# Delta-rule steps: decay rows loaded from ScalarE's queue, first and second join moved into chunk seven, wide join ahead of the last output

### Which function is being tuned?

```python
q, k, v = split(silu(causal_conv4(hidden @ W_qkv)))      # per channel, 4 taps
q, k = l2norm(q) * A ** -0.5, l2norm(k)
beta, g = sigmoid(hidden @ W_b), -exp(A_log) * softplus(hidden @ W_a + dt_bias)
decay = tril(exp(cumsum(g)[:, None] - cumsum(g)[None, :]))   # within a chunk
T = inverse(I + strict_tril((k * beta) @ k.T * decay))       # per chunk and head
for each chunk:                                              # state S carries on
    v_new = T @ (v * beta) - (T @ (k * beta * exp(cumsum(g)))) @ S
    out = exp(cumsum(g)) * (q @ S) + tril(q @ k.T * decay) @ v_new
    S = S * exp(g_total) + (k * exp(g_total - cumsum(g))).T @ v_new
y = rmsnorm(out * silu(hidden @ W_z)) @ W_out
```

### Which lines change?

The load of the decay rows into G is issued by ScalarE in chunk 4, behind the square of the keys, no longer by the sync queue; that square stands ahead of the start of the third convolution stage. In chunk 6 (the seventh) the first join stands between the last two pieces of the fourth convolution stage, and the second join at the end of that chunk, where the first join was; ScalarE's and VectorE's copies move with them. The first half of the wide join stands ahead of the last chunk's output. One turn of the keys moves from chunk 5 to the end of chunk 4, and the last tap of the first convolution stage from chunk 1 to chunk 2, behind the chunk's `rest`. The list of spare banks follows the new order.

```diff
-                 + only(scan, "z5") + only(conv, "nk") + only(follow, "kt0", "kt1") + only(scan, "z6", "z7")
-                 + only(follow, "x32") + only(scan, "yt0", "yt1") + only(follow, "y32") + only(scan, "o0", "o1"))
+                 + only(scan, "z5") + only(follow, "kt0") + only(conv, "nk") + only(follow, "kt1") + only(scan, "z6")
+                 + only(follow, "x32") + only(scan, "z7") + only(follow, "y32") + only(scan, "yt0", "yt1", "o0", "o1"))
...
 sync queue
-                if conv:
-                    if follow:
-                        sp.wait_ge(PT_ready, z["PT_ready"] + 2)
-                    sp.dma_start(t.G[:, :, :, :].rearrange("p c r l -> p c (r l)"),
-                                 a.rows[0, b, :, bass.ds(R * hc, R), :].rearrange("c r l -> c (r l)").partition_broadcast(P)
-                                 ).then_inc(rows_in, 16)
...
 TensorE, within a chunk c
-                    if follow and c == 7:
-                        out = take("y32")
...
                     if scan:
                         inverse(c)
                         queries(c)
...
                     if conv and c in (2, 4, 6):
-                        for i in (0, 1) if c == 2 else (2, 3):
-                            piece(c // 2, i)
+                        piece(c // 2, 0 if c == 2 else 2)
+                    if follow and c == 6:
+                        out = take("x32")
+                        pe.wait_ge(turned, z["turned"] + 1)
+                        since(pe, PT_ready, z["PT_ready"] + 2)
...
+                    if conv and c in (2, 4, 6):
+                        piece(c // 2, 1 if c == 2 else 3)
...
                     if follow and c == 5:
-                        for i in range(2):
-                            turn(f"kt{i}", [cut(key(o), 4 * i + j) for j in range(4)])
+                        turn("kt1", [cut(key(o), 4 + j) for j in range(4)])
+                    if follow and c == 7:
...
+                        pe.wait_ge(y_moved, z["y_moved"] + 1)
+                        pe.wait_ge(t_moved, z["t_moved"] + 1)
+                        for u in range(8):
+                            mm = x64(banks[5], u)
+                        mm.then_inc(joined, 1)
                     if scan:
                         if c < NC - 1:
                             state(c)
...
+                    if follow and c == 4:
+                        turn("kt0", [cut(key(o), j) for j in range(4)])
...
                     if follow and c == 6:
-                        out = take("x32")
-                        pe.wait_ge(turned, z["turned"] + 1)
-                        since(pe, PT_ready, z["PT_ready"] + 2)
+                        out = take("y32")
+                        pe.wait_ge(x_moved, z["x_moved"] + 1)
+                        moved(pe, "x32")
...
 ScalarE
                     if conv and c == 4:
+                        if past:
+                            act.wait_ge(spare_ready, at["po1"] + 1)
+                        if follow:
+                            act.wait_ge(spare_ready, at["nq"] + 1)
+                            act.wait_ge(PT_ready, z["PT_ready"] + 2)
+                        act.wait_ge(key_done, z["key_done"] + 1)
+                        act.activation(t.yq[:, :], t.ck[:, :], ACT.Square).then_inc(key_squared, 1)
+                        act.dma_start(t.G[:, :, :, :].rearrange("p c r l -> p c (r l)"),
+                                      a.rows[0, b, :, bass.ds(R * hc, R), :].rearrange("c r l -> c (r l)").partition_broadcast(P)
+                                      ).then_inc(rows_in, 16)
                         begin(2)
+                    if follow and c == 6:
+                        act.wait_ge(spare_ready, at["x32"] + 1)
...
 VectorE
                     if scan:
                         take_keys(c)
+                    if conv and c == 2:
+                        tap(0, 3)
...
-                    if follow and c == 7:
-                        dve.wait_ge(spare_ready, at["y32"] + 1)
...
                         gate_y(c)
                     if conv and c in (1, 3):
                         tap(c // 2, 2)
-                        tap(c // 2, 3)
+                    if conv and c == 3:
+                        tap(1, 3)
+                    if follow and c == 6:
+                        dve.wait_ge(spare_ready, at["y32"] + 1)
```

More of the change, by code:

```diff
@@ L1283, in _ @@
                     if conv and c in (2, 4, 6):
-                        for i in (0, 1) if c == 2 else (2, 3):
-                            piece(c // 2, i)
+                        piece(c // 2, 0 if c == 2 else 2)
[3 more added lines that the diff above has]
+                        since(pe, PT_ready, z["PT_ready"] + 2)
+                        for u in range(U):
+                            to = slice(u * S32, (u + 1) * S32)
+                            pe.matmul(banks[5][32:64, to], units(t.E[:, :, :, :])[0:32, u, 32:64], t.Tc[0:32, u, 0:S32],
+                                      start=True, stop=True)
+                            mm = pe.matmul(out[96:128, to], units(t.E[:, :, :, :])[64:96, u, 96:128], t.Tc[64:96, u, 0:S32],
+                                           start=True, stop=True)
+                        mm.then_inc(spare_ready, 1)
+                    if conv and c in (2, 4, 6):
+                        piece(c // 2, 1 if c == 2 else 3)
                     if past and c == 3:
@@ L1288, in _, with x64, t64 @@
                     if follow and c == 5:
-                        for i in range(2):
-                            turn(f"kt{i}", [cut(key(o), 4 * i + j) for j in range(4)])
+                        turn("kt1", [cut(key(o), 4 + j) for j in range(4)])
+                    if follow and c == 7:
+                        lo, hi = slice(0, 64), slice(64, 128)
+                        def x64(bank, u):
+                            return pe.matmul(bank[hi, u % 8 * 64:(u % 8 + 1) * 64], units(t.E[:, :, :, :])[lo, u, hi],
+                                             t.Tc[lo, u, :], start=True, stop=True)
+                        def t64(bank, u):
+                            return pe.matmul(bank[lo, u % 8 * 64:(u % 8 + 1) * 64], t.X64[hi, u, :], TT(o)[hi, u, hi],
+                                             start=True, stop=True)
+                        pe.wait_ge(y_moved, z["y_moved"] + 1)
[3 more added lines that the diff above has]
+                        mm.then_inc(joined, 1)
                     if scan:
@@ L1311, in _ @@
                     if follow and c == 6:
-                        out = take("x32")
-                        pe.wait_ge(turned, z["turned"] + 1)
-                        since(pe, PT_ready, z["PT_ready"] + 2)
+                        out = take("y32")
+                        pe.wait_ge(x_moved, z["x_moved"] + 1)
+                        moved(pe, "x32")
                         for u in range(U):
                             to = slice(u * S32, (u + 1) * S32)
-                            pe.matmul(banks[5][32:64, to], units(t.E[:, :, :, :])[0:32, u, 32:64], t.Tc[0:32, u, 0:S32],
-                                      start=True, stop=True)
-                            mm = pe.matmul(out[96:128, to], units(t.E[:, :, :, :])[64:96, u, 96:128], t.Tc[64:96, u, 0:S32],
-                                           start=True, stop=True)
+                            pe.matmul(banks[5][32:64, to], t.TTc[32:64, u, :], t.X32[32:64, u, :], start=True, stop=True)
+                            pe.matmul(out[64:96, to], t.X32[96:128, u, :], t.TTc[96:128, u, :], start=True, stop=True)
+                            mm = pe.matmul(banks[5][0:32, to], t.X32[32:64, u, :], t.TTc[32:64, u, :], start=True, stop=True)
                         mm.then_inc(spare_ready, 1)
@@ L1402, in scale_news, with move_k @@
                     act.activation(t.Un[:, c % 2, :], pair(banks[3]), ACT.Copy).then_inc(news_moved, 1)
+                def move_k(i):
+                    act.wait_ge(spare_ready, at[f"kt{i}"] + 1)
+                    act.activation(K(o)[:, 4 * i:4 * i + 4, :].rearrange("p c a -> p (c a)"), spare(f"kt{i}")[:, :],
+                                   ACT.Copy).then_inc(given(f"kt{i}"), 1)
                 def begin(s):
@@ L1449, in _ @@
                     if conv and c == 4:
-                        begin(2)
+                        if past:
[8 more added lines that the diff above has]
+                                      ).then_inc(rows_in, 16)
+                        begin(2)
+                    if follow and c == 6:
+                        act.wait_ge(spare_ready, at["x32"] + 1)
+                        for rows, bank in ((slice(32, 64), banks[5]), (slice(96, 128), spare("x32"))):
+                            act.activation(t.X32[rows, :, :], bank[rows, :].rearrange("p (u i) -> p u i", i=S32),
+                                           ACT.Copy).then_inc(x_moved if rows.start == 32 else given("x32"), 1)
                     if conv and c == 6:
@@ L1456, in _ @@
                     if follow and c == 5:
```

(12 more changed lines are left out.)

### What does the profiler show before the change?

One profiled execution on the slowest core, in us unless ns is written; L12 is line 12 of the kernel. 1 busy time (PEld: TensorE's weight loads), 2 busy tenths in 40 slices (PEclk: granted clock), 3 DMA queues, 4 the chain that ended last, 5 costly groups with the idle time before them and its releaser, 6 DMA issues. The chain is left out here.

```text
span 3290.1 us, 51641 instructions
## 1 busy us (share of the span) xinstructions
PE 2764.6 (84%) x18582; PEld 1937.1 (59%) x18590; DVE 1925.4 (59%) x3979; ACT 1350.8 (41%) x2539; POOL 1440.9 (44%) x3255
## 2 busy tenths in 40 slices
PE   5677584678899989899999899999989989988497
PEld 2444262356666666666666666666666666666243
DVE  5455444455666666666666666666666666664413
ACT  4233132244444544444444445444444444542111
POOL 0110030355555555555555555555655565554100
PEclk9788796789888999999999999999989998999799
DMA  1110000333332333333333323333233333231000
GB/s 47 34 33 22 27 1 19 49 67 56 61 62 53 58 52 69 59 63 52 69 58 67 63 52 59 55 73 55 62 54 69 57 68 59 52 69 26 27 0 26
DMA packets 377461, 165.00 MB, mean 50 GB/s; under 512 B 278016, under 2 KB 360832, under 8 KB 376704
## 3 DMA queue, kind: packets, MB, share of 16 engines
q1 hardware_dynamic: 377216, 161.80, 26.2%
HBM read 134.75 MB, written 19.66 MB: 47 GB/s over the span
## 5 line engine op out<-in xcount | busy, mean ns | idle before, releaser
L1138 PE MATMUL psum<-x,d_w 128*128 128x512 f32 x1024 | 499.2, 612 | 43.1 <-DVE d_cv L1538 23.3
L1091 POOL TENSOR_TENSOR d_inv<-d_inv,d_prod 128x126 f32<-128x126 f32 (+22 forms) x992 | 364.4, 367 | 77.7
L1087 POOL TENSOR_TENSOR d_prod<-d_inv,d_blk 128x126 f32<-128x126 f32 (+22 forms) x992 | 349.3, 352 | 109.4 <-DMA d_blk<-blocks 34.2
L1399 ACT ACTIVATE d_Und<-psum,d_sc 128x128 f32<-128x128 f32 x448 | 139.8, 364 | 489.8 <-PE psum L1188 489.8
L1138 PEld LDWEIGHTS psum<-x,d_w 128*128 128x128 f32 x1024 | 188.1, 196 | 198.3 <-issue 146.5
L1147 PE MATMUL psum<-d_wz,x 128*128 128x256 f32 x1024 | 271.3, 388 | 0.0
L1582 DVE SCALAR_TENSOR_TENSOR d_rest<-psum,d_mine,d_V 128x128 f32<-128x128 f32 x448 | 135.6, 344 | 210.3 <-PE psum L1246 210.3
L1538 DVE SCALAR_TENSOR_TENSOR d_cv<-psum,d_taps,d_cv 128x1023 f32<-128x1023 f32 (+2 forms) x192 | 243.3, 1267 | 20.1 <-ACT d_cv L1407 18.8
L1594 DVE SCALAR_TENSOR_TENSOR d_S<-d_S,d_mine,psum 128x128 f32<-128x128 f32 x384 | 116.4, 345 | 235.0 <-PE psum L1202 234.0
L1178 PE MATMUL psum<-d_yq,d_wo 128*128 128x512 f32 x520 | 250.8, 616 | 0.8 <-ACT d_yq L1385 0.8
L1188 PE MATMUL psum<-d_rest,d_TT 128*128 128x128 f32 x896 | 160.9, 305 | 59.9 <-DVE d_rest L1582 59.9
(11 more groups left out here) (295 smaller groups left out, 6239.7 us busy)
## 6 DMA issues: line engine op xcount, KB each, us to landing
d_G<-rows SPq DMA_DIRECT2D x32, 1024.0 KB, 13.9
d_qe<-rows SPq DMA_DIRECT2D x32, 1024.0 KB, 12.8
d_blk<-blocks SPq DMA_DIRECT2D x64, 256.0 KB, 4.0
d_w<-in_w_heads SPq DMA_DIRECT2D x17, 512.0 KB, 3.7
d_inv<-seed SPq DMA_DIRECT2D x32, 256.0 KB, 2.6
blocks<-d_E SPq DMA_DIRECT2D x128, 64.0 KB, 2.1
solved<-d_inv SPq DMA_DIRECT2D x64, 128.0 KB, 7.4
d_TTc<-solved SPq DMA_DIRECT2D x128, 64.0 KB, 2.3
```

The source lines that it names most:

```text
L1087: pool.tensor_tensor(prod, T[:, 0:m, j:j + 1].to_broadcast([P, m, w]), mid(A[:, j, j + 1:], m), ALU.mult).then_inc(solve_step, 1)
L1091: pool.tensor_tensor(T[:, 0:m, j + 1:], T[:, 0:m, j + 1:], prod, ALU.add).then_inc(solve_step, 1)
L1138: mm = pe.matmul(wide[:, j * W:(j + 1) * W], t.w[:, kt, w * P:(w + 1) * P], x[:, kt, b * L + j * W:b * L + (j + 1) * W], start=kt == 0, st ...
L1399: ins = act.activation(t.Und[:, c % 2, r * P:(r + 1) * P], banks[3][:, r * P:(r + 1) * P], ACT.Copy, scale=sc(b)[:, 2, c, r:r + 1])
```

### What were the times without the change?

| What | Value |
|---|---|
| Time, median of 3 runs | 3322.95 us (3311.07 to 3324.41) |
| Time of the profiled execution | 3291.86 us |
| Its span | 3290.1 us |
| Mean granted TensorE clock | 0.897 |
| Busy: TensorE matmul, VectorE, GpSimd, ScalarE | 84%, 59%, 44%, 41% |
| Load of the decay rows, issue to landing, median | 13.9 us (1024 KB) |
| Store of the solution to `solved`, each of two | 7.4 us (128 KB) |
| Store of the blocks, each of four | 2.1 us (64 KB) |
| Reload of the solution, each of eight | 2.3 us (64 KB) |

### Faster or slower?

Slower: a run takes 6.9% more time than it did.

The changed kernel takes 3549.37 us (median of 4 runs, 3540.37 to 3555.02) against 3322.14 us: a ratio of 1.0692, with a 95% interval of 1.0665 to 1.0718. It is 227 us slower. The profiled execution's span is 3553.3 us, with a mean granted TensorE clock of 0.863 (0.897 before).

What follows compares the result with a forecast made beforehand. The prediction took each step of about 74.6 us as bound by the triangular-solve loop, not a full TensorE. 3 to 4 us back less about 2.3 us added gave about 1.2 us a step, 37 us over 30 steps: 3285 us, range 3210 to 3395.

Steps and rivals of the forecast that it cites:

- Step one: Return of the solved blocks: with the rows on ScalarE's queue, 3 to 4 of 8.3 us a step come back.
- the wait of 8.3 us: Sync queue: time from issuing the solution's store, behind the decay rows, to issuing its reload.
- Step two: TensorE from first join to step's end: 2.7 us of work moves behind the join, charged at about 2.3 us.
- work saved ahead of the first join is waited again at it: TensorE before the first join: savings such as the key norm's 32.4 us are mostly waited again there.
- The other side that was named: Rows still hold the engines, return no earlier, 2.7 us added after the wait in 30 steps: 3404 us; slower 0.38.

### Why was the prediction wrong?

The prediction was 3285 us, 37 us faster; the kernel took 3549, 227 us slower (ratio 1.0692; 0.01 of a ratio is called a point below).

**The main cause.** The loss comes above all from the second join at the end of chunk six (the last but one), ahead of the last chunk's work. With that join and its VectorE copies alone put back into chunk seven, the ratio falls from 1.0692 to 1.0198: 4.9 of 6.9 points. The other 2.0 are about what the moved load of the decay rows costs by itself (1.0157). Moved up, the second join's three copies stand on VectorE ahead of the last chunk's `rest`, the value that TensorE's inverse product waits for, and TensorE's second turn of y waits for the copies too. TensorE idles 1.64 us a step at the turn and 0.82 us ahead of the inverse product, among short products. The turn's wait alone is not it: with the first join put back and the turns ahead of the second join, the turns did not wait for the copies, but the inverse product waited 3.0 us and the ratio was still 1.0568.

**How it costs so much.** It costs through the waits and through the clock behind them. Take the stretch from VectorE's transposes of the returned blocks, which release the first join, to the next step's store of blocks. It took 30.2 us, and 25.0 with the second join put back; the two waits are 2.5 of these 5.2 us. Over 29 steps the granted clock 12 to 18 us behind the transposes was 0.57 in the changed kernel and 0.98 before; in the steps looked at, a pair of projections there took 2.95 us in place of 1.98. The Trainium skill says in "TensorE: Matmul & The Clock Gate", section on the HAM clock gate, that the throttled state is the default and activity releases it. The traces agree: with unread products in the waits that clock was 1.00. Such products in the long wait ahead of the first join alone gave a ratio of 1.0502. With the two later waits filled as well it was 1.0285, and the stretch 25.2 us. So 4.1 of the 6.9 points came back with the order of the work unchanged. Of these, 1.9 belong to the wait ahead of the first join, whose low clock (0.53 in the first 6 us) is there with the second join put back as well. The other 2.2 came by filling the two later waits, and with them the clock of 1.00: about half of what the second join cost. How much of the other half is idle time, no run separates.

**Step one, "the store of the solution no longer stands in line behind the load of the decay rows, so 3 to 4 us come back": wrong.** On a queue of its own the store still waited for the load. In one step of the changed kernel none of its packets moved in the first 5 us behind its issue, while 398 packets of the load did; over 29 steps its first packet moved 5.9 us behind its issue on average. From the issue of the decay rows to the reload of the solution 16.0 to 16.6 us passed on average in every one of nine kernels, with the rows on either queue; without any such load store to reload took 3.5 us, against 8.9 beside it. The prediction read the wait of 8.3 us rightly as the rows' doing, and chose the wrong remedy: a later issue of the load makes the return later. It expected an issue some 4 us later and charged nothing for it; measured from the store of blocks the load was issued 0.8 us later, and the reload 0.9 us (45.2 us behind the store of blocks, against 44.3). The moved load alone, in the kernel before, gave a ratio of 1.0157. The Trainium skill says in "DMA: Bandwidth & Descriptors", section "Issuing engines are not separate DMA queues", that transfers issued by different engines run on the same 16 DMA engines and interleave. This case agrees in that the second queue brought nothing; the two transfers hardly interleaved, with 84 of the load's 1024 packets left when the store's first packet moved. What holds the store back is open, as the DMA engines' busy share in those 5 us was 71.5%.

**Step two, "the end of the step, from the first join on, grows by about 2.3 us": far too small, and for the wrong reason.** Behind the transposes it grew by 7.7 us. The prediction charged the convolution piece, state product, output and gate that now follow the first join. With the second join put back and the first left among the convolution pieces the ratio was 1.0198 (1.0173 to 1.0223); with both put back 1.0177 (1.0127 to 1.0226). So no cost of the early first join shows once the second is back. The prediction never followed VectorE's order, nor asked what clock the products behind a wait would have.

**Right, but incomplete:** that work saved ahead of the first join is waited again at it. The key norm's 32.4 us of waits are gone, while the wait at the join rose from 3.0 to 9.9 us a step. The longer wait also goes with a lower clock behind it: with the moved load alone the granted clock in the first 6 us behind the transposes fell from 0.67 to 0.51, and that stretch of the step grew by 1.1 us, though no join had moved.

**The other side that was named** (engines held by the rows, added work behind the wait, 3404 us) was right that the return comes no earlier. Its 81 us of added work behind the first join did not show, and it missed 145 us more: the second join and the clock.

**Left open:** the moved load alone (1.6 points) and the change without it (4.3) add up to 5.9, not 6.9. With intervals of 0.5 and 0.6 points this may be noise, or a cost that appears only together. The waits ahead of the first join are 7.0 and 8.0 us a step and together 9.9, but no run takes that point apart. Filling the waits of the kernel before was not tried.

### What carries over to other kernels?

When a product moves up on TensorE, follow its copies on the engine that makes them: whatever they push back there may be what the next product waits for. Here a second issuing queue bought no way past a large transfer. Issuing that transfer earlier, or after the small one, is what the 16 us from its issue to the reload suggest, but no run tried either. And before pricing idle time on TensorE by its length, look at the granted clock behind it.

### What was not expected of the hardware?

Adding work made the changed kernel faster: some 10 us of unread products a step took it from 1.0692 to 1.0285. The small store, on its own queue, did not take turns with the 1 MB load but moved when that was nearly through: it landed in 8.2 us as a median, against 2.8 us in the one solve that has no load of decay rows beside it.
